# The row of numbers and the one-hot row of three stages of a graph network kernel move from SBUF to a PSUM bank

## The edit

In `histograms` and `count_before_group` VectorE copies `k.iota` once into a PSUM tile, and the comparisons read this copy. `DirectSums` takes an optional PSUM tile `near`; `product_edges` gives it one, and there the row of numbers is read from it and the high one-hot row is written to it and read from it. The sheaf stage gives none and keeps both in SBUF. Instructions, shapes and order are otherwise as before.

```diff
@@ histograms
+    iota = c.ps(name + "_iota", [P, P])
...
         v.memset(oh_lo[0][0][:, 0:2, :], 0.0).then_inc(cleared, 1)
-        v.wait_ge(cleared, 1)
+        v.tensor_copy(iota[:, :], k.iota[:, :]).then_inc(cleared, 1)
+        v.wait_ge(cleared, 2)
...
                 v.tensor_tensor(oh_lo[o][b][:, part, :], bc(lo[:, at], [P, m, P], 2),
-                                bc(k.iota[:, :], [P, m, P], 1), ALU.is_equal).then_inc(ready, 1)
+                                bc(iota[:, :], [P, m, P], 1), ALU.is_equal).then_inc(ready, 1)
                 v.tensor_tensor(oh_hi[o][b][:, part, :], bc(hi[:, at], [P, m, NT], 2),
-                                bc(k.iota[:, 0:NT], [P, m, NT], 1), ALU.is_equal).then_inc(ready, 1)
+                                bc(iota[:, 0:NT], [P, m, NT], 1), ALU.is_equal).then_inc(ready, 1)
@@ count_before_group
+    iota = c.ps(name + "_iota", [P, P])
...
+    def vector_first(v):
+        v.tensor_copy(iota[:, :], k.iota[:, :]).then_inc(laid, 1)
+        v.wait_ge(laid, 1)
...
-        v.tensor_tensor(oh_lo[:, :, :], bc(k.src_lo[:, at], [P, GRP, P], 2), bc(k.iota[:, :], [P, GRP, P], 1),
+        v.tensor_tensor(oh_lo[:, :, :], bc(k.src_lo[:, at], [P, GRP, P], 2), bc(iota[:, :], [P, GRP, P], 1),
                         ALU.is_equal).then_inc(hot, 1)
         ch(v.tensor_tensor(oh_hi[:, :, :], bc(k.src_hi[:, at], [P, GRP, NT], 2),
-                           bc(k.iota[:, 0:NT], [P, GRP, NT], 1), ALU.is_equal))
+                           bc(iota[:, 0:NT], [P, GRP, NT], 1), ALU.is_equal))
@@ DirectSums
-    def __init__(self, c, name, wide):
-        self.wide = wide
+    def __init__(self, c, name, wide, near=None):
+        self.wide, self.near = wide, near
         self.oh_lo = [c.sb(f"{name}_ohl{b}", [P, P]) for b in range(2)]
-        self.oh_hi = [c.sb(f"{name}_ohh{b}", [P, NT]) for b in range(2)]
+        if near is None:
+            self.oh_hi = [c.sb(f"{name}_ohh{b}", [P, NT])[:, :] for b in range(2)]
+        else:
+            self.oh_hi = [near[:, P + b * NT:P + (b + 1) * NT] for b in range(2)]
...
+        self.iota = k.iota[:, :]
+        if self.near is not None:
+            self.iota = self.near[:, 0:P]
+            v.tensor_copy(self.iota, k.iota[:, :]).then_inc(self.laid, 1)
+            v.wait_ge(self.laid, 1)
...
-        v.tensor_tensor(self.oh_lo[b][:, :], k.iota[:, :], k.src_lo[:, at].to_broadcast([P, P]),
+        v.tensor_tensor(self.oh_lo[b][:, :], self.iota, k.src_lo[:, at].to_broadcast([P, P]),
                         ALU.is_equal).then_inc(self.made, 1)
-        v.tensor_tensor(self.oh_hi[b][:, :], k.iota[:, 0:NT], k.src_hi[:, at].to_broadcast([P, NT]),
+        v.tensor_tensor(self.oh_hi[b], self.iota[:, 0:NT], k.src_hi[:, at].to_broadcast([P, NT]),
                         ALU.is_equal).then_inc(self.hot, 1)
         v.wait_ge(self.hot, m + 5)
-        v.tensor_tensor(self.wide[b][:, :, :], bc(self.oh_hi[b][:, :], [P, NT, D], 2),
+        v.tensor_tensor(self.wide[b][:, :, :], bc(self.oh_hi[b], [P, NT, D], 2),
                         M[:, bass.ds(d, 1), 0:D].to_broadcast([P, NT, D]), ALU.mult).then_inc(self.made, 1)
@@ product_edges
-        sums = DirectSums(c, name + "d", wide)
+        sums = DirectSums(c, name + "d", wide, c.ps(name + "_near", [P, 512])[:, :])
```

More of the change, by code:

```diff
@@ L1088, in count_before_group @@
     r5 = c.sb(name + "_r5", [P, GRP])
-    rowed, hot, hotT, looked, added, copied, ranked = (
-        c.sem(name + s) for s in ("_rowed", "_hot", "_hotT", "_looked", "_added", "_copied", "_ranked"))
+    rowed, hot, hotT, looked, added, copied, ranked, laid = (
+        c.sem(name + s) for s in ("_rowed", "_hot", "_hotT", "_looked", "_added", "_copied", "_ranked", "_laid"))
+    def vector_first(v):
+        v.tensor_copy(iota[:, :], k.iota[:, :]).then_inc(laid, 1)
+        v.wait_ge(laid, 1)
     def vector(v, ch, i, q):
@@ L1138, in scalar @@
             a.activation(table[:, :], pT[:, 0:NT], ACT.Copy).then_inc(copied, 1)
-    return Side(vector, tensor, 3, [(q0, q0 + groups, False)], tensor_first=tensor_first, scalar=scalar,
+    return Side(vector, tensor, 3, [(q0, q0 + groups, False)], vector_first=vector_first, tensor_first=tensor_first,
+                scalar=scalar,
                 tensor_rows=tensor_rows)
@@ L1315, with vector_first @@
     BANKS = 4
-    def __init__(self, c, name, wide):
-        self.wide = wide
+    def __init__(self, c, name, wide, near=None):
+        self.wide, self.near = wide, near
         self.oh_lo = [c.sb(f"{name}_ohl{b}", [P, P]) for b in range(2)]
-        self.oh_hi = [c.sb(f"{name}_ohh{b}", [P, NT]) for b in range(2)]
+        if near is None:
+            self.oh_hi = [c.sb(f"{name}_ohh{b}", [P, NT])[:, :] for b in range(2)]
+        else:
+            self.oh_hi = [near[:, P + b * NT:P + (b + 1) * NT] for b in range(2)]
         self.acc = c.ps(name + "_acc", [P, self.BANKS, 512])
-        self.made, self.added, self.hot, self.out_sem = (
-            c.sem(name + s) for s in ("_made", "_added", "_hot", "_outs"))
+        self.made, self.added, self.hot, self.out_sem, self.laid = (
+            c.sem(name + s) for s in ("_made", "_added", "_hot", "_outs", "_laid"))
         self.w = NT // self.BANKS
-    def vector_first(self, v):
+    def vector_first(self, v, k):
+        self.iota = k.iota[:, :]
[3 more added lines that the diff above has]
+            v.wait_ge(self.laid, 1)
         for b in range(2):
@@ L1446, in _ @@
                 ch(v.memset(carry[:, 0:D], 0.0))
-                sums.vector_first(v)
+                sums.vector_first(v, k)
                 def take_off(out, y, n, part):
```

## The program it belongs to

```python
e = leaky_relu(alpha_s[src] + alpha_d[dst], SLOPE)     # GAT: rows gathered by src
m = segment_max(e, dst, num_segments=N)
...
msg = h[src_f] * norm[:, None]                         # convolution: rows gathered by src
out = segment_sum(msg, dst_f, num_segments=num_nodes)
...
m = einsum('ei,ej,ijh->eh', x_j, edge_attr, W_msg_tp)  # last layer: products of the edges
m = silu(m * norm_msg_tp) @ W_msg_lin * norm_lin
agg = segment_sum(m, row, num_segments=n_nodes)        # row = src, not sorted
```

## Where the time went without the edit

| | |
|---|---|
| median of 3 runs | 32,661.89 us (32,658.75 to 32,665.93) |
| profiled execution, its own time | 32,648.15 us |
| its span | 32,646.3 us |
| GpSimd (POOL) busy | 22,487.1 us, 69% of the span |
| VectorE (DVE) busy | 16,106.4 us, 49% |
| TensorE (PE) busy | 13,490.7 us, 41% |
| ScalarE (ACT) busy | 2,587.1 us, 8% |

### One profiled run, no edit

How to read it: one execution, slowest core, us unless ns; L and a number is a source line. 1 busy time by engine, 2 the same in 40 slices (tenths; PEclk the granted TensorE clock), 3 DMA queues, 4 the chain that set the end, 5 groups by cost and what they waited for, 6 DMA issues and landing times. The chain is left out here.

```text
span 32646.3 us, 266258 instructions
## 1 busy us (share of the span) xinstructions
PE 13490.7 (41%) x71326; PEld 10475.1 (32%) x71326; DVE 16106.4 (49%) x34560; ACT 2587.1 (8%) x3901; POOL 22487.1 (69%) x20275
## 2 busy tenths in 40 slices
PE   1111100211110177775777535454444441666663
PEld 1111100211110166664666423232323230454442
DVE  3434429344443677775777534444444443444442
ACT  0000000000000000000000001010101110333330
POOL 5777760477775288885888677777777774777772
PEclk5555555555555588886888756666666665777775
DMA  2111113111112311111111100000000002000001
GB/s 55 16 15 16 16 10 145 21 27 27 27 27 46 111 33 33 33 32 20 33 33 33 25 14 12 15 12 14 12 14 12 14 10 60 18 15 15 15 13 56
DMA packets 1117655, 946.20 MB, mean 29 GB/s; under 512 B 609084, under 2 KB 1060308, under 8 KB 1092308
## 3 DMA queue, kind: packets, MB, share of 16 engines
q1 hardware_dynamic: 468516, 706.27, 7.3%
q0 software_dynamic: 646368, 201.76, 6.5%
q10 hardware_dynamic: 1872, 28.29, 0.2%
HBM read 506.74 MB, written 428.17 MB: 29 GB/s over the span
## 5 line engine op out<-in xcount | busy, mean ns | idle before, releaser
L494 POOL DMA_INDIRECT g1g_G<-tab,g1g_stage x3125 | 3269.9, 1046 | 1239.1 <-issue 1025.8
L494 POOL DMA_INDIRECT se_G<-tab,se_stage x3125 | 3327.3, 1065 | 1085.9 <-issue 1072.9
L494 POOL DMA_INDIRECT g2g_G<-tab,g2g_stage x3125 | 2949.5, 944 | 1273.2 <-issue 1026.9
L1152 POOL DMA_INDIRECT messages<-pe_M,pe_rstage x2625 | 3183.1, 1213 | 905.2 <-issue 816.0
L1152 POOL DMA_INDIRECT messages<-se_M,se_rstage x2625 | 2977.1, 1134 | 865.5 <-issue 799.6
L494 POOL DMA_INDIRECT c2c_G<-tab16b,c2c_stage x2125 | 2736.8, 1288 | 856.0 <-issue 647.3
L494 POOL DMA_INDIRECT c1c_G<-tab,c1c_stage x2125 | 2765.9, 1302 | 793.8 <-issue 647.3
L1053 DVE SCALAR_TENSOR_TENSOR g2gh_junk<-g2gh_pB,g2gh_src_f,earlier 128x128 f32<-128x128 f32 (+4 forms) x2625 | 1454.1, 614 | 1952.6 <-POOLq L493 1929.7
L1567 PE MATMUL se_pTV<-ident,se_pair 128*32 128x128 f32 x3125 | 537.7, 312 | 4165.2 <-DVE se_pair L1474 4164.7
L739 PE MATMUL g1gh_acc<-g1gh_oh_hi,g1gh_oh_lo 128*128 128x100 bf16 x6250 | 538.9, 283 | 3745.8 <-DVE g1gh_oh_hi L719 3745.8
L1065 PE MATMUL g2gh_pB<-ident_b,src_lo 128*128 128x128 bf16 x2625 | 641.3, 286 | 3291.1 <-DVEq L1059 3250.2
(11 more groups left out here) (607 smaller groups left out, 34127.3 us busy)
## 6 DMA issues: line engine op xcount, KB each, us to landing
scans<-g1w_W SPq DMA_DIRECT2D x25, 3187.5 KB, 10.0
c1cm_row<-match SPq DMA_DIRECT2D x500, 128.0 KB, 3.0
c2cm_row<-match SPq DMA_DIRECT2D x500, 128.0 KB, 3.0
edges<-g2g_G SPq DMA_DIRECT2D x25, 2062.5 KB, 6.8
g2w_G<-edges SPq DMA_DIRECT2D x25, 2062.5 KB, 11.6
scans<-g2w_W SPq DMA_DIRECT2D x25, 2062.5 KB, 7.3
g1g_G<-tab,g1g_stage POOLq DMA_INDIRECT x3125, 2.4
g2g_G<-tab,g2g_stage POOLq DMA_INDIRECT x3125
```

What stands on the lines that cost most here:

```text
L494: g.indirect_dma_start(out=G[b][:, t, :], out_offset=None, in_=table, in_offset=bass.IndirectOffsetOnAxis(ap=stage[b][:, t:t + 1], axis=0) ...
L1152: g.indirect_dma_start(out=view, in_=M[b][:, DC + t, :], in_offset=None, out_offset=bass.IndirectOffsetOnAxis(ap=stage[b][:, t:t + 1], axis=0)
```

## On the chip

The kernel now needs 2.6% less time.

The changed kernel takes 31,813.59 us in the median, against 32,660.3 us of the kernel before beside it: a ratio of 0.9743, 95% interval 0.9732 to 0.9753. That is 847 us less, inside the range that was forecast and 29 us above the point. The traced execution has a span of 31,838.7 us, 807.6 us less than before.

The account below looks back on a forecast made before the run. GpSimd was taken to bound the stages touched, except the convolutions (VectorE and TensorE). Gains of 319 us in the first GAT gather, 520 in the product stage and 40 in the convolutions, together 880, gave 31,785 us, range 31,620 to 31,990.

Parts of the forecast that it names:

- Main cause: First GAT gather and product stage: GpSimd and VectorE hold each other up over SBUF; one VectorE operand in PSUM ends it.
- The sum: Whole kernel: first GAT gather, product stage and graph convolutions together gain 880 us.
- First gather: First GAT gather: 3125 transfers fall from 1046 to 944 ns, 319 us, all on GpSimd's path.
- Product stage: Product stage: transfers beside 500 direct columns fall from 2.04 to about 0.95 us, 545 us, of which 520 us counted.
- The floor of the product stage: Product stage: five-column groups every 5.01 us keep a chunk above 125 us plus start-up, estimated near GpSimd's 141 us.
- Convolutions: Graph convolutions: VectorE and TensorE set the pace, VectorE waits only 8.2 and 82.4 us for gathers; 40 us counted.
- The feared side: Whole kernel: PSUM operand doesn't free GpSimd, only lengthens VectorE's instructions, costing convolutions some 60 us: 32,720 us; chance of slower 0.03.

## Looking back

### Why the prediction was right

- **Main cause, as predicted.** The change frees GpSimd. Before, a transfer that GpSimd started while VectorE worked on two SBUF operands was held up until about the end of that instruction (2.04 us beside the 1.82 us multiplication that spreads a message); with one of the operands in PSUM it takes its usual 0.94 to 0.96 us. In the first GAT gather the mean fell from 1046 to 944 ns (320 us in all), in the product stage from 1213 to 1039 ns (454 us). With the very same code, but the new tiles in SBUF, the kernel took 1.0009 times the time before (0.9999 to 1.0019), and the transfers were at 1049 and 1211 ns: the place of the operand is the cause, and not the copy, its semaphores or VectorE's time.

- **The sum was better than its terms.** 319 us for the first GAT gather, 520 for the product stage and 40 for the convolutions made 880 us; the traces show 320, 453 and 78, together 851, and the medians differ by 847. That the total came within 29 us of the forecast is in part luck: the product stage was put 67 us too high and the convolutions 38 us too low.

- **Beside the Trainium skill.** The Trainium skill says, on the page "SBUF — State Buffer" under "Who interferes with whom", that a VectorE instruction with two SBUF inputs contends with a GpSimd instruction that reads SBUF, and that whoever starts first keeps the other out. The trace agrees for VectorE ahead: a transfer that starts 0.07 us into an outer product takes 1.59 us. The other way round it agrees only in part: a transfer that starts at nearly the same moment, 0.02 us after the outer product, takes 0.96 us and the outer product 0.88 instead of 0.82 us, so VectorE was kept out for 0.06 us and not for the whole transfer. The same passage of the Trainium skill infers that descriptor generation escapes a `tensor_tensor` because it needs only the write side. Here the indirect transfers were held for some 1.1 us beside one, and the measurement decides; which part of a transfer was held no run here shows.

- **First gather: the term was exact.** The gain was taken as 3125 x (1046 - 944) ns = 319 us, all of it on the path as VectorE waits for GpSimd there. 320 us went, and GpSimd's idle time stayed (1239.1 and 1239.5 us).

- **Product stage: the mechanism was right, the term 67 us too large.** 520 us were counted: 545 us for the 500 columns that are added on chip, each of which was to hold one transfer by 1.09 us while its message is spread, less an allowance for the other engines. The stage gave back 453 us. Over the whole stage the spreading multiplications had held transfers for 484 us and not 545. The 1.09 us was read in a stretch where transfers and VectorE run in step, with the transfer 0.6 us behind the multiplication's start; 369 transfers met it so, and 128 met it 0.8 us or more after its start and took 1.53 us on average. Now the multiplications hold transfers for 7 us, and the outer products hold them for 165 us instead of 151. With the high one-hot row alone put back in SBUF the kernel's ratio rose from 0.9743 to 0.9866, some 400 us.

- **The floor of the product stage was put a little too high.** The chain of VectorE, TensorE and ScalarE, with a group of five columns every 5.01 us, was estimated to stop the stage near 141 us per chunk. After the change GpSimd's busy and idle time is 3,636 us or 145 us per chunk, and GpSimd still sets the pace: with one operand of the outer products in PSUM as well, the trace shows the transfers 167 us shorter in sum, the idle time as it was, and 139 us per chunk. So the chain of the other engines lies at 139 us or lower, and it took nothing off the gain.

- **Convolutions: right that little comes, with the term too small.** 40 us were counted, as VectorE had waited only 8.2 and 82.4 us for gathers there; the trace shows 5 and 73 us, and the change made in the convolutions alone gave a ratio of 0.9972, 96 us. GpSimd lost 538 us of busy time there, and most of it came back as waits for stored chunks and behind the last gather. The gain is near VectorE's waits before: the term took less than half of them, without a reason. The second convolution varies with that wait: with the new tiles in SBUF it was 153.6 us, and the stage 70 us longer than before. Without 25 of the 85 gathers per chunk the kernel's ratio was 0.9745, the same as with them, so GpSimd does not set the pace. That VectorE and TensorE do is read from the trace and was not tested: in the changed kernel's second convolution VectorE waits 541 us for TensorE before one of its steps, and TensorE's three largest waits there, 783 us, are for VectorE.

- **The feared side did not come.** It was that a PSUM operand only makes VectorE's instructions longer. In the first GAT gather the comparison of 128 x 640 took 820 instead of 825 ns, and in the product stage the spreading multiplication took 1.82 us both times; only the short comparison that writes the high one-hot row to PSUM grew, from 255 to 260 ns.

### What to carry to other kernels

Where GpSimd issues indirect transfers back to back and sets the pace, look at the timeline for transfers of unequal length and at what VectorE does when the long ones start; if it reads two SBUF tiles there, try one of them in a spare PSUM bank: a constant one by a single copy, one that is made anew by writing it there. Size the gain by summing the excess over the whole stage (mean minus the floor that another stage shows, times the count), not by one stretch. In a stage that GpSimd doesn't pace, expect back about what the other engine had waited for GpSimd before the change, however many hundred us GpSimd saves: here 8.2 and 82.4 us, against 5 and 73 us that came in one trace and 20 and 83 us in another.

### What the runs showed of the hardware that was not expected

Whether a transfer is held depends on where it starts and not on how much of it overlaps. In the product stage of the changed kernel 19 transfers began within 0.03 us after the start of an outer product; none was held (0.95 to 0.96 us), though nearly all of each lay beside that product, and the product took 0.86 to 0.89 us instead of 0.82. The 11 that began 0.05 to 0.08 us after the start took 1.58 to 1.61 us. Where a transfer was held, its end did not depend on its start: 330 transfers that began 0.04 to 0.60 us into an outer product ended 0.83 to 0.85 us after that product's end.

Two SBUF tensors in one instruction may not be the only way to hold a transfer. In the convolutions VectorE makes one-hot rows with `tensor_scalar` from one float16 SBUF row and one number per lane (128 x 512, 481 ns each), and in the changed kernel the transfers that start under these instructions are over 944 ns by 449 and 476 us in the two stages, nearly all that is left there. The Trainium skill lists `tensor_scalar` on the page "SBUF — State Buffer" under "Who interferes with whom" among the operations that can take the ports shared with GpSimd, when their operands allow it; these sums agree. No run here moved that operand.
